# AdaLN block with attention and experts: first loads regrouped, TensorE's opening order changed, modulation broadcasts moved to GpSimd's queue

### Which function is being tuned?

```python
mod = silu(c) @ wmod                       # (4, 6, 256): sa, ca, ga, sb, cb, gb
ga, gb = keep_away_from_zero(ga, gb)       # |g| at least 0.25
h = layernorm(x) * (1 + ca) + sa           # x: (4, 256, 256)
x = x + ga * attention(h, w_attn, w_o)     # windows of 128, squared relu, no softmax
h = layernorm(x) * (1 + cb) + sb
x = x + gb * moe(h)                        # h + 32 experts, top 4, + a shared expert, after an rmsnorm
```

### What was edited?

`wa` is loaded in two transfers, its q and k parts and then its v part. The second part of `wm` goes from ScalarE's queue to SyncE's, behind `wo`. On TensorE the first modulation product comes ahead of the transposes of `x`, the transposes into `modT` come ahead of the fold of `wqk`, and `g_of(1)` comes behind `o_of(0)`; VectorE and ScalarE take the orders that belong to it. SyncE issues all eight fills at once. The store of the modulation rows and their broadcasts are issued by GpSimd; batch 0's broadcast is split into the attention gate (128 KB) and the other three rows (384 KB), each with a semaphore of its own.

```diff
             load_x(0)
-            sp.dma_start(wa[:, :, :], w_attn.rearrange("(o p) d -> p o d", p=P)).then_inc(wa_loaded, 16)
+            wa_blocks = w_attn.rearrange("(o p) d -> p o d", p=P)
+            sp.dma_start(wa[:, 0:2 * KB, :], wa_blocks[:, 0:2 * KB, :]).then_inc(wa_loaded, 16)
+            sp.dma_start(wa[:, 2 * KB:, :], wa_blocks[:, 2 * KB:, :]).then_inc(wv_loaded, 16)
             sp.dma_start(wo[:, :, :], w_o.rearrange("(k p) d -> p k d", p=P)).then_inc(wo_loaded, 16)
+            sp.dma_start(wm[:, :, 2 * D:], wmod.rearrange("(k p) n -> p k n", p=P)[:, :, 2 * D:]).then_inc(wm2_loaded, 16)
             load_x(1)
...
-            fill(0, 3)
-
-            sp.wait_ge(mod_step, 5)
-            sp.dma_start(mod_dram, mod[:, 2:6, :]).then_inc(mod_stored, 16)
-            sp.wait_ge(mod_stored, 16)
-            for b in range(B):
-                sp.dma_start(modB[:, b, :, :], mod_dram[b:b + 1].to_broadcast([P, 4, D])).then_inc(modB_loaded[b], 16)
-                if b == 1:
-                    fill(3, FILLS - 3)
+            for i in range(FILLS):
+                sp.dma_start(fill_rows[:, i * FILL * ROW:(i + 1) * FILL * ROW], zeros).then_inc(filled, 16)
...
             mm.then_inc(cT_mm, 1)
-            tp_x(0)
             pe.wait_ge(cT_ready, 1)
             mod_of(0, b_q)
+            tp_x(0)
+            pe.wait_ge(mod_copied, 1)
+            for j in range(2 * KB):
+                mm = pe.transpose(b_rt[:, 64 + j * B:64 + (j + 1) * B],
+                                  mod[:, j // KB, (j % KB) * P:(j % KB + 1) * P], ident[0:B, 0:B])
+            mm.then_inc(modT_mm, 1)
...
-            pe.wait_ge(mod_copied, 1)
-            for j in range(2 * KB):
-                mm = pe.transpose(b_rt[:, 64 + j * B:64 + (j + 1) * B],
-                                  mod[:, j // KB, (j % KB) * P:(j % KB + 1) * P], ident[0:B, 0:B])
-            mm.then_inc(modT_mm, 1)
             mod_of(1, b_k)
             mod_of(2, b_xn)
...
             pe.wait_ge(wT_ready, 2)
+            pe.wait_ge(wv_loaded, 16)
             fold(b_sim, lambda f: wa[:, 2 * KB + f, :], lambda f: woT[:, f, :])
...
             v_of(0)
-            g_of(1)
             for b in range(B):
                 o_of(b)
+                if b == 0:
+                    g_of(1)
...
                 dve.wait_ge(o_mm, b + 1)
-                dve.wait_ge(modB_loaded[b], 16)
                 if b:
+                    dve.wait_ge(modB_loaded[b], 16)
                     dve.wait_ge(res_done, b)
+                else:
+                    dve.wait_ge(gate0_loaded, 16)
...
                 if b:
                     dve.wait_ge(h2_ready, NT * b)
+                else:
+                    dve.wait_ge(modB_loaded[0], 16)
...
-            act_e.dma_start(wm[:, :, 2 * D:], wmod.rearrange("(k p) n -> p k n", p=P)[:, :, 2 * D:]).then_inc(wm2_loaded, 16)
...
             hT_of(1)
-            v_evac(0)
             for b in range(B):
                 act_e.wait_ge(relu_done, b + 1)
                 act_e.activation(attnT[:, b % 2, :], pos_sim[:, b % 2, :], ACT.Square, scale=1.0 / W).then_inc(attn_ready, 1)
                 if b == 0:
+                    v_evac(0)
...
+            pool.wait_ge(mod_step, 5)
+            pool.dma_start(mod_dram, mod[:, 2:6, :]).then_inc(mod_stored, 16)
+            pool.wait_ge(mod_stored, 16)
+            pool.dma_start(modB[:, 0, 0:1, :], mod_dram[0:1, 0:1].to_broadcast([P, 1, D])).then_inc(gate0_loaded, 16)
+            pool.dma_start(modB[:, 0, 1:4, :], mod_dram[0:1, 1:4].to_broadcast([P, 3, D])).then_inc(modB_loaded[0], 16)
+            for b in range(1, B):
+                pool.dma_start(modB[:, b, :, :], mod_dram[b:b + 1].to_broadcast([P, 4, D])).then_inc(modB_loaded[b], 16)
+
             for b in range(B):
                 dispatch(b)
```

More of the change, by code:

```diff
@@ L177, in two @@
             return b[:, :].rearrange("p (k n) -> p k n", k=2)
-        c_loaded, wm_loaded, wm2_loaded, wa_loaded = sem("c_loaded"), sem("wm_loaded"), sem("wm2_loaded"), sem("wa_loaded")
+        c_loaded, wm_loaded, wm2_loaded, wa_loaded, wv_loaded = [sem(s) for s in (
+            "c_loaded", "wm_loaded", "wm2_loaded", "wa_loaded", "wv_loaded")]
         x_loaded = [sem(f"x_loaded{b}") for b in range(B)]
@@ L191, in adaln_block @@
         modT_mm, modT_ready, mod_stored = sem("modT_mm"), sem("modT_ready"), sem("mod_stored")
+        gate0_loaded = sem("gate0_loaded")
         modB_loaded = [sem(f"modB_loaded{b}") for b in range(B)]
@@ L274, in _ @@
             fill_rows = slots_dram.rearrange("(p n) r -> p (n r)", p=P)
-            def fill(first, n):
-                for i in range(first, first + n):
-                    sp.dma_start(fill_rows[:, i * FILL * ROW:(i + 1) * FILL * ROW], zeros).then_inc(filled, 16)
-            fill(0, 3)
-            sp.wait_ge(mod_step, 5)
-            sp.dma_start(mod_dram, mod[:, 2:6, :]).then_inc(mod_stored, 16)
-            sp.wait_ge(mod_stored, 16)
-            for b in range(B):
-                sp.dma_start(modB[:, b, :, :], mod_dram[b:b + 1].to_broadcast([P, 4, D])).then_inc(modB_loaded[b], 16)
-                if b == 1:
-                    fill(3, FILLS - 3)
+            for i in range(FILLS):
+                sp.dma_start(fill_rows[:, i * FILL * ROW:(i + 1) * FILL * ROW], zeros).then_inc(filled, 16)
             sp.dma_start(shg[:, :, :], sh_gate.rearrange("(k p) n -> p k n", p=P)).then_inc(sh_loaded, 16)
@@ L807, in _ @@
             ln1_apply(0)
-            dve.wait_ge(wT_mm, 1)
-            dve.tensor_copy(wqk[:, :, :], two(b_sim)).then_inc(wT_ready, 1)
             dve.wait_ge(modT_mm, 1)
@@ L814, in _ @@
                                   b_rt[:, 64 + i * KB * B:64 + (i + 1) * KB * B], plus, None, ALU.add).then_inc(modT_ready, 1)
+            dve.wait_ge(wT_mm, 1)
+            dve.tensor_copy(wqk[:, :, :], two(b_sim)).then_inc(wT_ready, 1)
             dve.wait_ge(wT_mm, 2)
```

### What did one profiled run look like?

How to read it: one execution, slowest core, us unless ns; L and a number is a source line. 1 busy time by engine, 2 the same in 40 slices (tenths; PEclk the granted TensorE clock), 3 DMA queues, 4 the chain that set the end, 5 groups by cost and what they waited for, 6 DMA issues and landing times.

```text
span 199.7 us, 3336 instructions
## 1 busy us (share of the span) xinstructions
PE 143.5 (72%) x775; PEld 117.6 (59%) x776; DVE 119.7 (60%) x394; ACT 65.7 (33%) x146; POOL 90.1 (45%) x111
## 2 busy tenths in 40 slices
PE   7599999978485459406999899979998893009800
PEld 5156887867364348305999799957977782007500
DVE  6245686989979357921365567746676665027910
ACT  3233247535122500303454344424454762000000
POOL 6000000007778777730057566776566447105650
PEclk9999999999888857975799999999999999556985
DMA  5999599999933322237479999799999912179630
GB/s 180 387 391 425 127 383 428 415 347 353 363 116 108 112 108 108 82 93 234 108 191 295 301 306 343 261 271 267 340 287 323 354 66 78 39 285 412 250 105 0
DMA packets 31400, 48.15 MB, mean 241 GB/s; under 512 B 3935, under 2 KB 26245, under 8 KB 30352
## 3 DMA queue, kind: packets, MB, share of 16 engines
q1 hardware_dynamic: 25880, 36.69, 54.8%
q0 software_dynamic: 3792, 8.53, 11.6%
q10 hardware_dynamic: 1704, 2.63, 3.5%
HBM read 29.59 MB, written 20.20 MB: 249 GB/s over the span
## 4 chain that ended last, share of the span: by engine, by line
PE 39%; DVE 19%; DMA 15%; issue 10%; POOL 6%; ACT 3%; SPq 3%; POOLq 1%; DVEq 0%
PE bank L588 13%; PE bank L599 7%; PE bank L574 5%; DMA sb_xin<-slots 4%; DMA sb_wa<-in_L_attn_w_attn_dram 4%; POOL slots L1119 4%; DMA contrib<-sb_eo,sb_back_i 3%; DMA sb_contrib<-contrib 2%; DVE sb_contrib L938 2%; PE bank L361 2%; PE bank L462 2%; PE bank L643 2%; DVE sb_bn L652 2%; DVE sb_res L692 1%; DVE sb_gated L685 1%
## 5 line engine op out<-in xcount | busy, mean ns | idle before, releaser
L1190 POOL DMA_INDIRECT contrib<-sb_eo,sb_back_i x47 | 45.7, 973 | 37.8 <-DVE sb_back_i L896 22.0
L1119 POOL DMA_INDIRECT slots<-sb_rows,sb_slot_i x32 | 32.1, 1004 | 50.3 <-DVE sb_slot_i L775 40.9
L588 PE MATMUL bank<-sb_xT,sb_w_sb 128*128 128x128 f32 (+3 forms) x256 | 40.5, 303 | 3.4 <-ACT sb_xT L1047 1.9
L588 PEld LDWEIGHTS bank<-sb_xT,sb_w_sb 128*128 128x128 f32 x256 | 35.7, 198 | 5.5 <-issue 5.1
L1047 ACT ACTIVATE sb_xT<-bank 128x512 f32<-128x512 f32 x32 | 19.1, 597 | 29.9 <-PE bank L574 28.4
L599 PE MATMUL bank<-sb_w_sb,sb_act 128*128 128x256 f32 x94 | 25.8, 383 | 1.1 <-DVE sb_eo L906 0.6
L901 DVE TENSOR_TENSOR sb_act<-sb_g_act,bank 128x256 f32<-128x256 f32 x32 | 13.5, 421 | 20.0 <-ACT sb_g_act L1052 16.5
L574 PE MATMUL bank<-sb_ident,sb_xin 128*128 128x128 f32 x94 | 16.7, 291 | 10.5 <-DMA sb_xin<-slots 10.3
L906 DVE COPY sb_eo<-bank 128x512 f32<-128x512 f32 x32 | 21.8, 681 | 0.0
L574 PEld LDWEIGHTS bank<-sb_ident,sb_xin 128*128 128x128 f32 x94 | 12.7, 150 | 14.9 <-issue 12.4
L643 PE MATMUL bank<-sb_contrib,sb_wm 128*128 128x256 f32 x32 | 8.9, 439 | 13.9 <-DMA sb_contrib<-contrib 13.9
(11 more groups left out here) (143 smaller groups left out, 225.5 us busy)
## 6 DMA issues: line engine op xcount, KB each, us to landing
slots<-sb_contrib SPq DMA_DIRECT2D x8, 1056.0 KB, 11.8
sb_w_sb<-in_L_ffn_w_dram SPq DMA_DIRECT2D x32, 256.0 KB, 4.1
sb_xin<-slots SPq DMA_DIRECT2D x16, 264.0 KB, 5.0
sb_w_sb<-in_L_ffn_w_dram SPq DMA_DIRECT2D x32, 128.0 KB, 4.8
sb_contrib<-contrib SPq DMA_DIRECT2D x8, 512.0 KB, 6.8
sb_xin<-slots SPq DMA_DIRECT2D x16, 132.0 KB, 3.8
sb_modB<-mod_rows SPq DMA_DIRECT2D x4, 512.0 KB, 11.6
sb_res<-in_L_attn_x_dram SPq DMA_DIRECT2D x4, 256.0 KB, 9.3
```

The lines of the kernel that those rows point to most:

```text
L588: mm = pe.matmul(two((b_q, b_k)[u % 2])[:, i, 0:width], w13_sb[:, u, k, i * I:(i + 1) * I], xT[:, u % 2, k, 0:width], start=(k == 0), stop ...
L1119: pool.indirect_dma_start(slots_dram, bass.IndirectOffsetOnAxis(ap=slot_i[:, j, k:k + 1], axis=0), rows[:, j, :], None, bounds_check=E * C ...
L1190: pool.indirect_dma_start(contrib_dram, bass.IndirectOffsetOnAxis(ap=back_i[:, r, h:h + 1], axis=0), eo[:, r, h, :], None, bounds_check=la ...
```

### How long did it take before?

| what | before |
|---|---|
| median of 3 runs | 201.12 us |
| the profiled execution's own time / its span | 201.48 us / 199.7 us |
| TensorE (PE) busy | 143.5 us, 72% |
| VectorE (DVE) busy | 119.7 us, 60% |
| ScalarE (ACT) busy | 65.7 us, 33% |
| GpSimd (POOL) busy | 90.1 us, 45% |
| PE busy from 10 to 17 us | 6.89 us |
| DVE busy from 35 to 45 us | 9.20 us |
| fills `slots<-sb_contrib`, x8, each | 1056 KB, 11.8 us to landing |
| broadcasts `sb_modB<-mod_rows`, x4, each | 512 KB, 11.6 us to landing (4.9 to 17.9) |
| `wa`, 768 KB | 8.7 us to landing |

### What did the forecast say?

Bound by a chain through TensorE and the modulation, then VectorE, TensorE and ScalarE handing on four batches. 201.1 plus 1.6 us for late broadcasts gave about 202.6 us, 8 times in 10 between 200.2 and 205.2.

### Faster or slower?

New time over old: 1.0341, so slower.

The changed kernel takes 207.24 us (median of 5 runs, 206.67 to 215.07), the kernel before 201.12 us in the same comparison. Ratios and their intervals leave out executions more than 1.5% above the fastest of their kernel, while medians and ranges take in all of them. The ratio is 1.0341, with a 95% interval of [1.0295, 1.0386]: slower, by 6 to 7 us. The profiled execution of the changed kernel is the one of 215.07 us, about 8 us longer than the others. What the other 4 us are isn't shown. So its absolute times are read with care, and the lengths of its waits are what counts here.

The account below looks back on a forecast made before the run.

Parts of the forecast that it names:

- The fold starts near 10 us, and the modulation is complete near 19.0: TensorE's opening: fold of `wqk` starts near 10 us as before; 0.41 us of transposes saved, modulation about 0.4 us earlier.
- The first `gated` could start near 26.2, but the second gains nothing: Attention outputs: first `gated` near 26.2 in place of 27.53; second gains nothing, as the product at 31.24 still needs `g_of(1)`.
- With the round trip and GpSimd's issue the gate lands near 28.3: Batch 0's gate broadcast: taking packet turns with a fill, 128 KB pays for 1184 KB, 2.8 us; landing near 28.3.
- near 31.5: Batch 0's remaining 384 KB pays for 1440 KB, 3.4 us; lands 1.6 us late for first `centred`, at 29.87 before.
- A shift there reaches the end whole: From second `gated`, at 34.87, VectorE, TensorE and ScalarE hand four batches on, so any shift reaches the end whole.
- The rival, that small transfers get through within about 7 us of the store,: Small broadcasts pass the fills within about 7 us of the store; the head's 0.4 us stays; 200.7 us.

### Why was the prediction wrong?

The forecast was 202.6 us and the result 207.24 us. That the kernel would be slower, and through the broadcasts beside the fills, was right. Which of the broadcasts is late, by what path and by how much, was not.

**The main cause.** The store of the modulation rows and the broadcast of batch 0's gate, one after the other, now run beside the fills, and the first `gated` waits for them. From the complete modulation to the first `gated` the kernel before needs 8.1 us and the changed one 14.9 us. With the last five fills, and what SyncE loads behind them, held back until batch 1's broadcast had landed, and all else as changed, the store took 2.3 us, the gate 3.3 us, and the kernel 201.82 us (ratio 1.0047 [0.9995, 1.0098]). With the queues exchanged, so that GpSimd issued the fills and SyncE the broadcasts ahead of those loads, store and gate took 5.6 and 9.5 us and the kernel 207.27 us (ratio 1.0375 [1.0301, 1.0449]). So it is the fills in flight that cost the time, and neither the queue that issues nor the new opening. The profiled executions of the changed kernel itself took 215.07 and 211.62 us, and none near its usual 207 us was profiled; the one with the queues exchanged, of 206.39 us, stands in for them.

- **"The fold starts near 10 us, and the modulation is complete near 19.0": right where TensorE ran at full rate.** With the fills held back the fold started at 9.86 and the modulation was complete at 18.85; with the queues exchanged, at 9.91 and 18.91.
- **"The first `gated` could start near 26.2, but the second gains nothing": right.** With the fills held back they started at 26.43 and 34.76, against 27.53 and 34.87 before. Moving `g_of(1)` behind the first output only changes which part of TensorE's work the first batch waits for; the second output needs all of it.
- **"With the round trip and GpSimd's issue the gate lands near 28.3": this step failed.** From 19.0 that is 9.3 us: 2.8 for the gate's turns with a fill's packets, and 6.5 for store, round trip and issue, of which only the store's 2.1 us, read on idle DMA engines, has a source. Measured, from the complete modulation to the first `gated`, were 14.9 us in the changed kernel and 15.3 us with the queues exchanged. The pace of the turns was as assumed: in the microsecond from 29 to 30 of that kernel 50 broadcast packets went beside 48 fill packets. On this the Trainium skill, "DMA: Bandwidth & Descriptors", Queues, rings and completion order, says that each DMA engine goes round the queues that have work, a packet at a time, and the trace agrees with these 50 and 48. What the sum lacked is a delay before the first packet. With the queues exchanged the store, issued at 18.93, moved nothing until 23.2, and the gate, issued at 24.54, nothing until 28.8; in the changed kernel these two delays were 4.5 and 4.4 us. With the fills held back, and the first three running out, they were 1.4 and 1.3 us. So the fills add some 3 us, and add it twice, because the broadcast reads what the store has written. With the queues exchanged the gate's last packet, 1.6 us behind the 127 others, cost some more.
- **The other three rows of batch 0 land "near 31.5", 1.6 us too late for `centred`, "and relu, square and second output follow": the wrong transfer and the wrong path.** (28.3 and the 3.4 us counted for these rows are 31.7, a small slip.) In the changed kernel the other three rows landed near 39.4, before VectorE came to `centred`, which reads them, at 40.63. With the queues exchanged VectorE waited 0.96 us for them, but relu and square were done at 40.92 all the same, before TensorE's product in front of the second output ended at 41.66. What was late is the gate: with the queues exchanged the first `gated` was 6.6 us later than before (34.17 against 27.53), and through ScalarE's `hT` and that product the second was 8.9 us later (43.76 against 34.87). The 2.3 us more are TensorE's. It waited 6.44 us for the chain behind `gated`, and ran the next product in 3.78 us where it had taken 1.99 us, and the second attention output behind it in 2.07 us for 1.58 us. Its busy time by stretches (stretch, its length, then busy us and instructions of PE, PEld, DVE, ACT and POOL, granted clock, DMA share, GB/s) shows the clock:

```profile
31.00:37.80 6.80, 0.44 (x4) 0.25 (x3) 2.60 (x7) 1.17 (x3) 0.00 (x0) 0.89 1.01 354
37.80:41.60 3.80, 3.72 (x9) 3.00 (x10) 3.02 (x9) 1.75 (x7) 0.00 (x0) 0.50 0.99 310
```

After 6.4 us without work the granted clock is 0.50, the lower level of 1.2 GHz. The Trainium skill, "TensorE: Matmul & The Clock Gate", Part 1, says that the lower clock is what an idle TensorE falls back to, and this row agrees. The prediction had no such term.

- **"A shift there reaches the end whole": true up to the experts, and mixed beyond.** With the queues exchanged the first expert's rows arrived at 100.3 us, 9.0 us later than before (91.3), since GpSimd issues 32 dispatches at a steady 1.28 us or so from the first on. But from there to the first load for the combination it took 79.0 us, against 83.4 us before, and the spans differ by 4.9 us; the medians of the two kernels differ by 7.2 us. In the changed kernel's execution of 215.07 us the rows arrived 13.7 us later than before and the span is 13.6 us longer: there the shift came through whole, with 82.6 us for that stretch. With the fills held back it took 83.1 us. Why it was shorter in the one execution isn't shown.
- **The rival, that small transfers get through within about 7 us of the store,** did not come about: it was 5.7 us for the store and 8.5 us for the gate behind it.

What the new opening is worth by itself stays open. With fills and broadcasts put back as before, four executions took 197.9 to 204.93 us, and the profiled one had TensorE's first product at half rate. That half rate isn't the cause of the loss: with the queues exchanged TensorE ran that product at full rate, in 1.88 us, and the kernel still took 207.27 us.

### What carries over to other kernels?

Count a small transfer that something waits for by its time beside what else is in flight, not by its time on idle DMA engines: here 16 KB took 5.7 us beside the fills and 2.3 us with most of them held back, and two such transfers in a row cost the kernel 3.4%. Issuing it from another engine's queue didn't help: store and gate took 5.7 and 8.5 us on GpSimd's queue and 5.6 and 9.5 us on SyncE's, and the two queues shared one set of 16 DMA engines (83.1% and 14.5% of it in one microsecond). A gap in the bulk traffic did: three fills before the broadcasts and five after them. And when the first consumer of a chain is made ready earlier, look at what the second one needs before counting the gain: here, with the fills held back, the first `gated` came 1.1 us earlier and the second 0.1 us.

### What was not expected of the hardware?

- Beside a stream of about 420 GB/s the first packet of another queue's transfer appeared 4.3 to 4.7 us after its issue, whichever of the two queues carried the stream, and 1.3 to 1.4 us after it where the stream was running out or gone. Fill packets of 2112 bytes instead of 8448 left that delay at 4.7 us for the store, the store at 6.3 us, and the kernel at a ratio of 1.043 [1.0316, 1.0544]. So it isn't a fixed count of packets; whether it goes by bytes or by time stays open.
- TensorE's first modulation product ran at full rate in some executions (1.88 us for four matmuls, in the kernel before, with the fills held back and with the queues exchanged) and at half rate in others (3.57 us, in both profiled executions of the changed kernel, with only fills and broadcasts changed, with only loads and order changed, and with the small fill packets). The profile puts the granted clock at 1.00 there in both cases. With the changed order TensorE had stood idle for 1.59 and 1.74 us ahead of the fast ones and for 1.82 to 2.88 us ahead of the slow ones. With the order of before, in which the transposes of `x` come first, it was 1.94 us ahead of a fast one and 1.81 us ahead of a slow one. What decides it isn't shown.
